# Which engine masks the last pair of weights: a conditional residual layer on one core

## The edit

VectorE makes the two products of the last pair, after it has masked unit 5 and before the two small splits of group 1. GpSimd keeps pairs 1 and 2, and does its last three pieces in place right behind pair 2, without a wait for the small splits. TensorE's unit 6 and the load into the last x slot wait for VectorE's count.

```diff
-            sp.wait_ge(masked_by_pool, 2 * (PAIRS - 1))
+            sp.wait_ge(masked_by_pool, 2 * (PAIRS - 2))
+            sp.wait_ge(masked_by_dve, 4)
             load_group(XS - 1)
...
-            behind_pair = (None, (0,), (1,), (2, 3))
-            for j in range(1, PAIRS):
+            behind_pair = (None, (0,), (1, 2, 3))
+            for j in range(1, PAIRS - 1):
...
-                if j == PAIRS - 1:
-
-                    pool.wait_ge(w_lo_ready, 2)
...
-                    if u % 2 == 0 and q % 2 == 0:
+                    if u == EARLY and q % 2 == 0:
+
+                        pe.wait_ge(masked_by_dve, 3 + q // 2)
+                    elif u % 2 == 0 and q % 2 == 0:
 
                         pe.wait_ge(masked_by_pool, u - 1 + q // 2)
...
-            dve.wait_ge(masked_loaded[0], 16)
-            for i in range(2):
-                nc.vector.tensor_tensor(blocks[:, 0, half_of(i)], staged(0)[:, 0:BANK][:, half_of(i)],
-                                        staged(0)[:, BANK:SLOT][:, half_of(i)], ALU.mult).then_inc(masked_by_dve, 1)
+            def mask_pair(j):
+
+                dve.wait_ge(masked_loaded[j], 16)
+                for i in range(2):
+                    nc.vector.tensor_tensor(blocks[:, 2 * j, half_of(i)], staged(j)[:, 0:BANK][:, half_of(i)],
+                                            staged(j)[:, BANK:SLOT][:, half_of(i)], ALU.mult).then_inc(masked_by_dve, 1)
+
+            mask_pair(0)
...
                 if u == EARLY:
+                    mask_pair(PAIRS - 1)
                     low_piece(0)
                     low_piece(1)
```

## What the kernel has to compute

```python
masked_w = weight * mask[None, :, :]               # (8, 256, 256) * (256, 256)
w_bot = jnp.einsum('bg,got->bot', y, masked_w)     # y: (32, 8)
out = x + jnp.einsum('bnt,bot->bno', x, w_bot) + bias
```

## Baseline

| | before |
|---|---|
| median of 3 runs | 67.03 us (66.65 to 67.19) |
| profiled execution: its time, its span | 67.07 us, 65.3 us |
| granted TensorE clock, mean | 0.997 |
| TensorE / VectorE / ScalarE / GpSimd busy | 93% / 74% / 73% / 14% |
| chain that ended last, TensorE's share | 90% |

### Profiler output for the unedited kernel

How to read it: one execution, slowest core, us unless ns; L and a number is a source line. 1 busy time by engine, 2 the same in 40 slices (tenths; PEclk the granted TensorE clock), 3 DMA queues, 4 the chain that set the end, 5 groups by cost and what they waited for, 6 DMA issues and landing times.

```text
span 65.3 us, 1500 instructions
## 1 busy us (share of the span) xinstructions
PE 60.6 (93%) x645; PEld 55.9 (86%) x645; DVE 48.5 (74%) x34; ACT 47.9 (73%) x40; POOL 8.9 (14%) x19
## 2 busy tenths in 40 slices
PE   2999999999899999999999999999999999999910
PEld 1269787878788899999999999999999999999900
DVE  2107989979948989999999999978999993240200
ACT  2502876993889999999999699999869986005520
POOL 5500978056700000000000000000000000000000
PEclk9999999999999999999999999999999999999998
DMA  0798999999997138946998999999999229918493
GB/s 0 244 409 326 404 419 409 409 439 414 427 387 306 45 60 336 389 186 238 231 261 236 412 432 439 397 419 447 389 422 419 88 98 404 402 60 329 166 373 114
DMA packets 5334, 20.21 MB, mean 310 GB/s; under 512 B 592, under 2 KB 1104, under 8 KB 4432
## 3 DMA queue, kind: packets, MB, share of 16 engines
q1 hardware_dynamic: 5040, 19.89, 78.9%
q10 hardware_dynamic: 288, 0.23, 1.2%
HBM read 11.73 MB, written 8.39 MB: 308 GB/s over the span
## 4 chain that ended last, share of the span: by engine, by line
PE 90%; ACT 4%; issue 1%; DVE 0%
PE slots L430 20%; PE slots L432 20%; PE slots L431 20%; PE slots L334 12%; PE slots L450 11%; PE slots L439 4%; ACT w_raw L533 3%; PE slots L328 3%; ACT weights L562 1%; DVE zeros L570 0%
## 5 line engine op out<-in xcount | busy, mean ns | idle before, releaser
L430 PE MATMUL slots<-x_hi,w_hi 128*128 128x256 f32 x112 | 31.5, 281 | 0.0
L431 PE MATMUL slots<-x_lo,w_hi 128*128 128x256 f32 x112 | 31.3, 279 | 0.0
L432 PE MATMUL slots<-x_hi,w_lo 128*128 128x256 f32 x112 | 31.3, 279 | 0.0
L430 PEld LDWEIGHTS slots<-x_hi,w_hi 128*128 128x128 f32 x112 | 21.1, 188 | 0.0
L431 PEld LDWEIGHTS slots<-x_lo,w_hi 128*128 128x128 f32 x112 | 21.0, 188 | 0.0
L432 PEld LDWEIGHTS slots<-x_hi,w_lo 128*128 128x128 f32 x112 | 21.0, 188 | 0.0
L584 DVE TENSOR_TENSOR x_lo<-x_ring,x_hi 128x2048 fp32r<-128x2048 f32 (+1 forms) x8 | 16.1, 2020 | 0.6 <-ACT x_hi L490 0.6
L490 ACT CAST x_hi<-x_ring 128x2048 fp32r<-128x2048 f32 (+1 forms) x8 | 13.4, 1692 | 1.4 <-DMA x_ring<-in_x 1.4
L510 ACT ACTIVATE weights<-slots,smalls 128x1024 f32<-128x1024 f32 x10 | 10.8, 1116 | 4.7 <-PE slots L432 4.7
L593 DVE TENSOR_TENSOR w_lo<-w_raw,w_hi 128x2048 fp32r<-128x2048 f32 x6 | 13.7, 2285 | 0.2 <-ACT w_hi L498 0.2
L498 ACT CAST w_hi<-w_raw 128x2048 fp32r<-128x2048 f32 x6 | 11.4, 1907 | 0.0
(11 more groups left out here) (25 smaller groups left out, 19.1 us busy)
## 6 DMA issues: line engine op xcount, KB each, us to landing
out<-weights SPq DMA_DIRECT2D x15, 512.0 KB, 5.0
x_ring<-in_x SPq DMA_DIRECT2D x7, 1024.0 KB, 9.7
x_ring<-in_first SPq DMA_DIRECT2D x6, 512.0 KB, 6.5
weights<-in_first SPq DMA_DIRECT2D x4, 256.0 KB, 5.8
out<-weights SPq DMA_DIRECT2D x1, 256.0 KB, 2.4
out<-weights SPq DMA_DIRECT2D x1, 128.0 KB, 2.3
out<-weights ACTq DMA_DIRECT2D x1, 128.0 KB, 2.1
smalls<-in_small ACTq DMA_DIRECT2D x1, 97.0 KB, 3.1
```

Of the source, the lines that this page charges most:

```text
L430: nc.tensor.matmul(dst, wh, xh, start=(k == 0), stop=False)
L431: nc.tensor.matmul(dst, wh, xl, start=False, stop=False)
L432: last = nc.tensor.matmul(dst, wl, xh, start=False, stop=(k == KC - 1))
```

## Timing with the edit

Faster: a run takes 0.58% less time than it did.

The change was measured in 22 runs beside 22 of the kernel before: a ratio of 0.9942, with a 95% interval of 0.9915 to 0.9968. That is 0.6% faster, about 0.4 us of 66.8. The medians of all 22 runs are 66.79 and 66.80 us, so by them nothing was gained. Single executions of the first 22 lie between 66.61 and 67.53 us before and between 65.96 and 67.67 after (one at 69.05). So the times put the gain between nothing and 0.7 us; what the change does is read from the traces.

A forecast was written before the change was run, and what follows sets the result against it. The prediction took TensorE, busy 93% of the span, to set the end; of up to 0.69 us saved in unit 6 it counted 0.5, so 67.03 - 0.5 = 66.5 us, with a range of 66.0 to 67.2.

The forecast's parts named there:

- TensorE's wait: Unit 6 on TensorE, waiting for GpSimd's last-pair masks: 1.82 us against unit 5's 1.13, saving up to 0.69 us.
- VectorE's price: VectorE's small splits begin 0.42 us later, at 14.56, but take about 0.65 each instead of 1.04, ending near 15.9, not 16.22.
- The pieces in place: GpSimd's last three pieces, moved to about 10.5 to 12.4 us, have long slack.
- Nothing gives it back later: After the changed stretch, nothing later in the kernel has to give back the 0.5 us gain.
- The strongest way to the other side: Splits stay at 1.04 each or the load lands late; VectorE falls 0.4 to 0.9 behind, about 67.4 us.
- the sum: Whole kernel: 67.03 - 0.5 = 66.5 us, the 0.5 taken from TensorE's saving of up to 0.69.
- unit 6's other load or its identities: In TensorE's unit 6, these may keep a part of the 0.69 us saving, so 0.5 was taken.

## Afterwards

### Why the prediction was right, and where its sum was off

The main cause of what was gained is the one that was forecast: TensorE no longer waits, inside the unit of the last pair (unit 6), for masks that GpSimd ended at 15.67 us. That unit takes 1.10 us in the chain of waits where it took 1.82. The gain is read over one stretch: from the early product, the half of the first group's first product that stands between units 5 and 6, to the first split product, the first one made from high and low splits. That stretch is 9.77 us instead of 10.49. The gain stays because VectorE, which took over the masks, is at the same time rid of GpSimd's reading beside it.

- **TensorE's wait** was priced at up to 0.69 us; the traces show 0.72. That it is this wait was tested with VectorE left free: when unit 6 was made to wait for two fills of zeros by GpSimd, which read nothing, the stretch grew by 0.84 us and the time by 1.3% against the same fills without the wait.
- **VectorE's price** was forecast as masks done at 14.56 and splits of 0.65 us each, ended near 15.9. Measured: masks begun at 13.78 and splits of 0.64 each, ended at 15.73. The splits became shorter for the reason that was given, that GpSimd's masks no longer run beside them. With GpSimd making two products beside the change, masks and splits took 3.09 us instead of 2.03, TensorE waited for VectorE's block of unit 7 and again for a split of x at the second group, and the whole gain was gone (ratio 1.0032, 0.9998 to 1.0067). With fills beside the same splits they stayed at 1.29 us for both.
- The Trainium skill states such a rule in the page "SBUF — State Buffer", section "Who interferes with whom": a VectorE instruction with two SBUF inputs contends with a GpSimd instruction that reads SBUF, and not with one that only writes it. The traces agree, with 1.81 us for two splits beside products and 1.29 beside fills.
- **The pieces in place**, GpSimd's three last ones, which were moved ahead and said to have long slack, ran at 10.49 to 12.33, where 10.5 to 12.4 was forecast. Moved alone, with GpSimd still masking the last pair, they left the stretch at 10.54 us and the time within its noise (0.9918 to 1.0001).
- **Nothing gives it back later**, as forecast: from the first split product to the start of VectorE's last instruction it is 38.54 us before, and 38.54 and 38.55 in the two traces of the change.
- **The strongest way to the other side**, VectorE falling behind, was priced at about 67.4 us and did not happen. It is a real one: the run with products beside the change is just that case, and it took 67.01 us, 0.3% above the kernel before by its ratio, not shown to be slower.

Where it was off: the sum took 0.5 us, to allow that unit 6's other load or its identities keep a part of the 0.69. They kept nothing; the stretch gave 0.72. Yet the first measurement shows 0.4 us by its ratio, and the medians of all 22 runs no difference, so that 0.4 came out near the 0.5 of the sum is in part luck. The prediction had read one execution and taken the time at which TensorE comes to unit 6 as fixed. It is not: in the two traces of the change the early product starts at 12.63 and at 13.42, and this moves the end as much as the change does. The late starts follow one early load, the other half of the second pair's weights: in the six traces whose chain of waits goes through it, it landed 5.06 to 6.18 us after its issue, and the early product started 5.06 to 5.16 us after it had landed.

Where TensorE comes late, a wait for GpSimd may be over before it starts: in one traced execution fills that were to hold unit 6 back ended at 14.61, and unit 6 began at 14.99 and took 1.10 us. These fills had begun at 12.85, with the last pair's load there already. Masks of 1.87 us, begun then, would have ended near 14.7, by an estimate from these numbers, and there would have been no wait to take away. That the kernel before loses its wait in this way in its late executions is inferred, as no trace of it shows one. Why the load lands at different times was not tried.

### What to carry to other kernels

Moving work from a slow idle engine to a busy one can be free: two masks of 0.38 us each went to VectorE, and it ended its splits 0.6 us earlier, counted from the early product (3.10 instead of 3.71 us), as the work that left GpSimd had been stretching them and a wait of 0.40 lay ahead of them. So price both sides, the wait that goes and what the two engines did to each other. When the time varies from run to run by more than the change is worth, measure in each trace from an event just ahead of the change to one behind it: 10.49 against 9.77 us was plain where the medians, 66.80 and 66.79, showed nothing. But such a stretch is that of one execution. What the change is worth over all of them depends on how often the wait is there to be taken away, so trace an early and a late execution of both kernels.

### What the runs showed of the hardware

VectorE and GpSimd stretched each other when both read two inputs. Two products of GpSimd took 1.42 us with VectorE at work on TensorE's results and 1.85 beside masks and splits; VectorE's masks and splits took 2.03 alone and 3.09 beside the products. The two stretches, 0.43 and 1.06, sum to 1.49, about GpSimd's own 1.42, as if one engine waited out the other's instruction. That is an estimate from these four numbers of one trace, and it is not shown to be a rule: in the three other traces with both at work (the kernel before, the pieces moved alone, and products that unit 6 was to wait for) the same sum gives 1.13 to 1.29 us, and no row shows the single waits.

In the traces with the pieces alone and with products beside, without and with unit 6 told to wait for them, the time from the first split product to the start of VectorE's last instruction was 38.91, 39.05 and 39.08 us instead of 38.54, though the granted clock was 1.00 through all the groups; 0.22 of the last two is the wait for the split of x. What slowed TensorE by the other 0.3 to 0.4 us stays open.
